# A fourth pair of stack buffers, and an earlier start of the row maxima, in two attention stages

### What is the reference?

```python
x = x + 0.5 * moe0(layernorm(x))            # 8 experts, top 2
x = x + causal_attention(layernorm(x))      # with a memory gate
x = x + 0.5 * moe0(layernorm(x))
x = x + 0.5 * block1(layernorm(x))          # full attention inside, then 9 expert networks
x = x + window_attention(layernorm(x))      # each query sees keys within 32 positions
x = x + 0.5 * block1(layernorm(x))          # full attention again
# attention, per head:
scores = q @ k.T * scale                    # masked where causal or windowed
p = softmax(scores)                         # exp(scores - rowmax) / sum
out = p @ v
```

### What was edited?

`BUFFERS` goes from 3 to 4, so QS, KS and their semaphores exist four times, and GpSimd fills one more pair at the start. Before the list of events is walked, SyncE fills buffers 1 and 2 as before; buffer 3 is filled right after the rows of job 0 are sent. Later fills are for job j + 4 in place of j + 3. In the windowed and quarter stages `lead` and `rows_lead` go from 0.8 and 0.4 to 1.4 and 0.85; the causal and full stages keep theirs.

```diff
-BUFFERS = 3
+BUFFERS = 4
...
-        self.lead, self.rows_lead = {"causal": (0.45, 0.2), "full": (0.3, 0.15)}.get(kind, (0.8, 0.4))
+        self.lead, self.rows_lead = {"causal": (0.45, 0.2), "full": (0.3, 0.15)}.get(kind, (1.4, 0.85))
...
-                for j in range(1, BUFFERS):
+                for j in range(1, BUFFERS - 1):
                     fill(j)
                 for what, j, x in mode.schedule():
                     if what == "rows":
...
                             sp.dma_start(QS[j % BUFFERS][at:at + PARTS, 0:mode.QW].rearrange("m (t q) -> m t q", q=P),
                                          max_rows[j % 2][rows * hh:rows * (hh + 1), :]).then_inc(rows_in[j % 2], 16)
+                        if j == 0:
+                            fill(BUFFERS - 1)
```

### What does the profiler show before the change?

The page is one execution under the profiler, slowest core; times in us unless marked ns, Lnnn a source line. Parts: engine busy times, 40 slices in busy tenths (PEclk is TensorE's granted clock), DMA queues, the critical chain, the costliest instruction groups (busy, mean ns, idle before and its releaser), DMA issues.

```text
span 1464.0 us, 26544 instructions; the slowest of 8 cores (1448.5 to 1464.0 us)
## 1 busy us (share of the span) xinstructions
PE 1169.3 (80%) x11087; PEld 785.0 (54%) x11087; DVE 756.7 (52%) x1555; ACT 636.5 (43%) x873; POOL 124.4 (8%) x293
## 2 busy tenths in 40 slices
PE   3899999715989899867997499998799857764777
PEld 3799999312444444446996022223699634541347
DVE  5322221668787877735224788882522343244633
ACT  2444444411555555643443077777444312222543
POOL 3000000182210000000002000000000000100100
PEclk9999999855999999986998599999899867665759
DMA  5000000110111111000110201101011041003113
GB/s 127 8 19 26 15 22 2 14 20 1 24 25 24 25 24 25 14 30 8 44 37 1 34 13 21 16 13 31 22 34 40 8 123 47 14 2 84 30 37 98
DMA packets 46584, 44.01 MB, mean 30 GB/s; under 512 B 8865, under 2 KB 32514, under 8 KB 46466
## 3 DMA queue, kind: packets, MB, share of 16 engines
q1 hardware_dynamic: 46466, 42.32, 13.2%
HBM read 26.04 MB, written 5.44 MB: 22 GB/s over the span
## 4 chain that ended last, share of the span: by engine, by line
PE 57%; DVE 21%; DMA 7%; SPq 5%; ACT 5%; issue 3%; POOL 2%; DVEq 0%; ACTq 0%; POOLq 0%
PE pO L978 17%; PE banks L965 13%; DVE negmax L1792 11%; PE pO L1164 6%; DMA QS<-max_rows 4%; PE banks L1129 3%; PE banks L1107 3%; PE banks L1087 2%; PE pO L1178 2%; SPq L699 2%; SPq L650 2%; DVE XN L1572 2%; PE banks L905 1%; DVE W L1809 1%; PE pO L881 1%
## 5 line engine op out<-in xcount | busy, mean ns | idle before, releaser
L1792 DVE TENSOR_REDUCE negmax<-banks 128x2 f32<-128x1024 f32 (+4 forms) x384 | 399.5, 1066 | 172.9 <-PE banks L1087 85.4
L1382 ACT ACTIVATE hidden<-banks,bias 128x512 f32<-128x512 f32 (+1 forms) x300 | 190.8, 663 | 249.3 <-PE banks L965 249.1
L978 PEld LDWEIGHTS pO<-W,hidden 128*128 128x128 f32 x2256 | 262.9, 192 | 4.8
L978 PE MATMUL pO<-W,hidden 128*128 128x128 f32 x2256 | 263.8, 275 | 0.0
L1673 DVE SCALAR_TENSOR_TENSOR X<-pO,coef,X 128x128 f32<-128x128 f32 x282 | 79.9, 345 | 325.8 <-PE pO L978 325.8
L965 PE MATMUL banks<-XS,W1S 128*128 128x512 f32 (+1 forms) x900 | 216.9, 391 | 11.6 <-DVE W1S L1701 8.9
L1456 ACT ACTIVATE XN<-banks 128x1024 f32<-128x1024 f32 x160 | 163.6, 1027 | 123.1 <-PE banks L1087 88.1
L1107 PE MATMUL banks<-KS,QS 48*128 48x512 bf16 x704 | 137.5, 395 | 89.8 <-DVE negmax L1792 56.1
L965 PEld LDWEIGHTS banks<-XS,W1S 128*128 128x128 f32 x900 | 160.9, 193 | 41.2 <-issue 7.0
L1129 PE MATMUL banks<-QS,KS 51*128 51x512 bf16 (+3 forms) x768 | 125.7, 360 | 47.4 <-DMA QS<-max_rows 32.5
L1107 PEld LDWEIGHTS banks<-KS,QS 48*128 48x128 bf16 x704 | 34.6, 95 | 198.2 <-issue 105.1
(11 more groups left out here) (234 smaller groups left out, 1040.8 us busy)
## 6 DMA issues: line engine op xcount, KB each, us to landing
W<-in_L_ffn_W_dram SPq DMA_DIRECT2D x64, 256.0 KB, 3.1
k_stack_dram<-Kp SPq DMA_DIRECT2D x12, 272.0 KB, 3.6
KS<-k_stack_dram SPq DMA_DIRECT2D x28, 102.0 KB
KS<-Kp SPq DMA_DIRECT2D x52, 51.0 KB
QS<-Qp SPq DMA_DIRECT2D x50, 48.0 KB
KS<-Kp SPq DMA_DIRECT2D x52, 34.0 KB
QS<-Qp SPq DMA_DIRECT2D x50, 32.0 KB
q_stack_dram<-Qp SPq DMA_DIRECT2D x6, 256.0 KB, 3.3
```

Of the source, the lines that this page charges most:

```text
L978: ins = pe.matmul(y[:, r * P:(r + 1) * P], hidden[u % 2][:, c, r * P:(r + 1) * P], W2[k][:, c, :], start=(c == 0), stop=(c == FC - 1))
L1382: act.activation(hidden[u % 2][:, c, 0:w], pU[c][:, 0:w], ACT.Gelu, bias=bias1[k][:, c:c + 1]).then_inc(gelu_done, 1)
L1792: dve.tensor_reduce(dst, src, AX_X, ALU.max, negate=True).then_inc(a_free, 1)
```

### What were the times without the change?

| what | us |
|---|---|
| measured time, median | 1468.8 |
| the profiled execution's own time | 1465.81 |
| its span, slowest core | 1464.0 |
| TensorE busy in the span | 1169.3 |
| VectorE / ScalarE busy in the span | 756.7 / 636.5 |
| windowed stage, 1206 to 1291 us: TensorE / VectorE / ScalarE busy of 85 | 64.21 / 26.19 / 21.18 |
| quarter stage, 1336 to 1405 us: TensorE / VectorE / ScalarE busy of 69 | 55.10 / 37.41 / 36.76 |
| granted TensorE clock in these two windows (1 is full) | 0.70 and 0.67 |
| one unit of maxima on VectorE, quarter stage / windowed stage | 1.23 / 0.96 |
| one fill of QS / of KS with a constant on GpSimd, near the start | 0.96 / 1.01 |

### What was predicted before the run?

TensorE does most of the work in the windowed and quarter stages, stopped once a job by the rows' transfer. 30.3 us of waits, less 5 returning and 4 for starts, leaves 21 to 22: 1468.8 - 21.8 = 1447.0 us, range 1438 to 1458.

### What happened to the run time?

Change in run time: -3.8%.

| | us |
|---|---|
| predicted | 1447, range 1438 to 1458 |
| before, median of 4 runs | 1470.7 |
| after, median of 4 runs (1407.94 to 1423.21) | 1410.37 |
| ratio, 95% interval | 0.9617 [0.9571, 0.9664] |

A forecast was written before the change was run, and what follows sets the result against it.

The forecast's parts named there:

- The waits that go: Windowed and quarter stages: TensorE's waits for rows, 18.2 and 9.4 us, and 2.7 of stack waits go; 30.3 us in sum.
- waits that return: A tenth to a third of the removed waits return as short waits on the banks or ScalarE, say 5 us.
- longer starts: Three more units of maxima run before a stage's first scores; 2 us charged for each of two stages, 4 in all.
- the first stack load: Quarter stage: of the 9.3 us that the maxima wait for stacks in KS, 6.6 is this load, which stays.
- The clock: Windowed and quarter stages: a fuller TensorE may get a better clock than 0.70 and 0.67, adding some us; not summed.
- the fourth pair with 2.7 us: Quarter stage: stacks asked for about 0.85 jobs before the maxima need them, against 0.45, so 2.7 us of waits go.
- the 0.85-job lead of the rows: Windowed stage: rows sent 0.85 jobs ahead, not 0.4, some 4 us more room, covers the 2.5 us wait per job.
- The far side: Two further stack loads crowd the rows' queue, waits stay, longer starts are lost: 1473 us; slower by over 0.5% 0.02.

### Why was the prediction wrong?

Direction right, size wrong: 22 us forecast, from 1468.8, and 60.3 measured (1470.7 to 1410.4; 0.9617 [0.9571, 0.9664]).

The main cause: in the windowed and the quarter stage, the last two attentions and the only ones whose leads changed, TensorE had stood idle once a job until the maxima's rows had come by DMA, 2.1 to 3.0 us and 0.8 to 1.7 us, and its clock had been low for much of both stages. With a fourth pair of buffers and earlier maxima and rows the waits are gone and the same matmuls take less time. On one core, number 5, the two stages took 214.0 us before and 160.2 after. Idle time of TensorE accounts for 20.6 us of it, and 33.2 us is the busy time of the same matmuls, 145.7 before and 112.4 after, at a granted clock of 0.90 and 0.74 in place of 0.71 and 0.60. (Medians over the eight cores: 22.8 us idle time, 32.5 us busy time.) That the wait held the clock down is shown for the windowed stage; for the quarter stage it is not, as told below.

- **The waits that go.** I summed 30.3 us of waits, took off 9 for waits that return and for longer starts, and used 21.8; the terms as written come to 21.3. Idle time fell by 20.6 us on that core. The waits for rows went from 29.0 to 2.3 us, the first stack load (6.4 us) stayed as I had said, and the short waits for VectorE's maxima grew from 1.7 to 7.2 us, near the 5 that I had allowed. This term came out right in its sum.
- **The clock, the step that failed.** I wrote that a fuller TensorE "may be granted a better clock", adding "some us", and put nothing in the sum. It is the largest term, 33 us. It could have been read from the kernel before: its clock was 0.70 and 0.67 in these stages with TensorE busy 76% and 80% of the time, and the timeline of the windowed stage showed the same group of value products at 1.08 us soon after the wait and at 0.65 later in the job. A job of 7.75 us of matmuls at mixed clock is one of 6.08 at full clock; that is 1.7 us a job on top of the 2.5 of idle time, and 10.34 us became 6.14. The Trainium skill, in "TensorE: Matmul & The Clock Gate", section "HAM oscillation — how this bites in real kernels", describes this pattern, a DMA wait in each iteration after which the array starts cold again. In the windowed stage the trace agrees: in its middle jobs on core 5 the long durations (1.08 us) recur behind the wait and the short ones (0.65 us) later in the job, as the array goes between its levels of 1.2 and 2.4 GHz.
- **That idleness lowers the clock.** I filled the wait of the kernel before with 2.1 us of matmuls of no use per job and kept the dependence on the rows. Over the eight cores the kernel's own matmuls then took 63.6 us in place of 71.8 in the windowed stage and 58.4 in place of 71.6 in the quarter stage; in the changed kernel they take 54.1 and 59.3. The filling thus gave back 8 of the 18 us in the first and the whole difference in the second. The other way round, with four pairs and early maxima but the wait for the rows kept, they took 68.4 us in the windowed stage. One windowed job had 6.09 us of own matmuls in place of 7.75. So the clock follows how busy TensorE is kept and is not a property of these stages. The run was no faster overall: some windowed jobs still lost the clock, the filling outlasted the shorter wait of the quarter stage, and the stages ahead took 10 us longer, for a reason not found.
- **The quarter stage is not explained by its wait.** With four pairs and early maxima, but the rows sent 0.4 jobs ahead as before, TensorE waited for them 10.1 us in 8 jobs of the quarter stage on core 5, 1.4 more than before, and its busy time was 61.1 us, against 75.6 before and 59.3 after the change. Its value products ran in 0.65 us for five jobs in a row behind waits of 1.4 to 1.7 us. In the kernel before they took 1.08 us for the last 31 us of the stage, behind waits of 0.8, 0.8 and 1.3 us. So about 12 of the 32.5 us of the clock term lie in a stage (71.6 to 59.3 us, medians) where removing this wait gave only about 1 us of them (60.5 to 59.3). The fourth pair alone gave 2.6; what of the two together with the early maxima lets the clock rise there stays open.
- **Which part of the change does it.** I credited the 0.85-job lead of the rows with the windowed stage's gain and the fourth pair with 2.7 us. No part does it alone. Four pairs with the old leads: 0.9961 of before. Rows 0.6 jobs ahead with three pairs and the maxima where they were: 0.9837, as the wait moved to the front of the rows' transpose, where TensorE waited 18.5 us for GpSimd's parts. Four pairs and early maxima with the rows at 0.4 jobs: 0.9830, the wait for the rows back at 20.7 and 10.1 us. Both leads raised (1.2 and 0.7) with three pairs: 1.0002 [0.9953, 1.0051], with 41 us of waits for the stacks, against 12.8 before. The same with four: 0.9643 [0.9616, 0.9669].
- **Why the parts don't add up.** In the windowed stage, 100.5 us before, the partial versions took 91 to 99 us and the full ones 65 and 67. As long as one wait of 1 to 3 us is left in most jobs of this stage, wherever it stands, most of its idle time and of the low clock is still paid. Only when the last one goes does the clock stay up: 0.89 there, against 0.73 to 0.78 in the partial versions.
- **The far side.** I feared that stack loads would crowd the rows' queue. Rows were waited for 2.3 us in all after the change. I had charged 2 us to each stage for a longer start. On core 5 the time from the first maxima product to the first scores went from 15.1 to 15.2 us in the windowed stage and from 13.3 to 14.4 in the quarter stage; what came back at the ends was not read.

### What carries over to other kernels?

When TensorE waits once in every short iteration, price the wait with the clock: take the busy time of an iteration from a stretch where its matmuls show their short durations, not from the stage's mean. This told the windowed stage well; in the quarter stage the clock rose with the wait still there, so a stage's clock has to be looked up in the trace after each step. Then follow the whole chain behind the wait, here last maximum, parts, transpose, DMA, scores, and the buffers that let the maxima run early, and give room to every link at once: single links tried one by one were worth 0 to 2%, together 4%. A change that gains nothing alone, here the fourth pair, can be the one that the others need.

### What was not expected of the hardware?

- In the windowed stage one wait of 2.1 to 3.0 us (core 5) in a job of about 10 us, with TensorE busy seven tenths of the stage, went with a mean granted clock of 0.68 to 0.72 on the eight cores; without it the stage had 0.83 to 0.92.
- The fall does not come at the wait itself: in four windowed jobs in a row on core 5 the first score products after it still ran short (0.41 us for 16), and the gather 0.8 us later was already long (1.30 to 1.40 us against 1.11).
- With three pairs and both leads raised, three waits in a row of 2.2 to 3.4 us for the stacks, in the windowed stage of core 5, were each followed by a gather at the lower level throughout (1.90 us).
- In the quarter stage of the kernel with four pairs, early maxima and late rows, waits of 1.4 to 1.7 us once a job of about 7 us left the higher level in place for five jobs; behind the next one, of 1.94 to 1.98 us, the lower level had come, on all eight cores.
